# Attention's scores in two PSUM banks of two heads each, turned tokens and logits in a bank of their own

### Which function is being tuned?

```python
scale = HEAD_DIM ** (-0.5)
qkv = einsum('nchw,oc->nohw', layernorm_c(x), w_qkv)          # then a depthwise 3x3 convolution and rotary
attn = einsum('nahwe,nahwkle->nahwkl', q, kg) * scale         # each token against its 7x7 neighbours
attn = softmax(attn)
out = einsum('nahwp,nahwpe->nahwe', attn, vg)
x = x + einsum('nchw,oc->nohw', out, w_out) + b_out
t = layernorm_t(tokens(x))
router_logits = einsum('bsd,ed->bse', t, router_w) + bias
topk_p, topk_i = top_k(softmax(router_logits), 6)
# each choice gets a rank among the choices of its expert; ranks of 768 or more are dropped
x = tokens(x) + shared_ffn(t) + sum over the 6 choices of gate * expert_ffn(t)
```

### Which lines change?

The two heads of a unit now write their scores into two halves of one bank, and two banks take turns. TensorE waits once for each unit, until the unit two before has been masked; VectorE waits for both heads before it masks the first. The bank that comes free, `ps_r`, takes turned tokens, logits and ranks; `ps_x` keeps the spread and the projection. Waits between the two groups are gone. The projection gets a wait on its own predecessor (`x1_done`).

```diff
--- before.py
+++ after.py
@@ -439,10 +439,11 @@
         ended = sb("ended", [E, NB])
         be_f, br_f, slot_f, turn_f = sb("be_f", [1, NB]), sb("br_f", [1, NB]), sb("slot_f", [1, NB]), sb("turn_f", [1, 1])
         lists_f = sb("lists_f", [1, NB // 32, P // 32, 32])
-        ps_s = [ps(f"ps_s{b}") for b in range(3)]
+        ps_s = [ps(f"ps_s{b}") for b in range(2)]
         ps_t = [ps(f"ps_t{b}") for b in range(2)]
         ps_o = [ps(f"ps_o{b}") for b in range(2)]
-        ps_x = ps("ps_x")
+        ps_x, ps_r = ps("ps_x"), ps("ps_r")
+        HALF = CH // 2
 
         q_in = [sem(f"q_in{s}") for s in range(2)]
         q_tiled, widened = sem("q_tiled"), sem("widened")
@@ -535,10 +536,10 @@
                     if w == 0 and t == 0:
                         pe.wait_ge(strip_in[s % 2], 16 * (s // 2 + 1))
                         pe.wait_ge(q_tiled, NH * (s + 1))
+                    wait(pe, masked, 2 * (u - 1))
                     for a in range(2):
-                        m, h = 2 * u + a, 2 * (w % 2) + a
-                        wait(pe, masked, m - 2)
-                        nc.tensor.matmul(ps_s[m % 3][:, 0:KEYS].rearrange("p (r c) -> p r c", c=K_COLS), q_tile[s % 2][:, h, t, :],
+                        h = 2 * (w % 2) + a
+                        nc.tensor.matmul(ps_s[u % 2][:, a * HALF:a * HALF + KEYS].rearrange("p (r c) -> p r c", c=K_COLS), q_tile[s % 2][:, h, t, :],
                                          k[s % 2][:, h, :, FIRST_COL[t]:FIRST_COL[t] + K_COLS], start=True, stop=True).then_inc(scored, 1)
 
                 def turn_heads(u):
@@ -568,46 +569,38 @@
                     r = tokens_at(i, 5)
                     if r is not None:
                         pe.wait_ge(tn_done, r + 1)
-                        wait(pe, x1_done, min(r + 2, NT))
                         wait(pe, logits_read, r)
                         wait(pe, ranks_read, r - 1)
                         for c in range(CC):
                             at = slice(c * P, (c + 1) * P)
-                            last = nc.tensor.transpose(ps_x[:, at], tn[r % 2][:, at], ident)
+                            last = nc.tensor.transpose(ps_r[:, at], tn[r % 2][:, at], ident)
                         last.then_inc(tnT_done, 1)
                     r = tokens_at(i, 6)
                     if r is not None:
                         pe.wait_ge(tnT_copied, r + 1)
-                        nc.tensor.matmul(ps_x[:, 0:E], ones[0:1, :], rb[:, :], start=True, stop=False)
+                        nc.tensor.matmul(ps_r[:, 0:E], ones[0:1, :], rb[:, :], start=True, stop=False)
                         for c in range(CC):
-                            last = nc.tensor.matmul(ps_x[:, 0:E], tnT[:, c * P:(c + 1) * P], rw[:, c, :], start=False, stop=c == CC - 1)
+                            last = nc.tensor.matmul(ps_r[:, 0:E], tnT[:, c * P:(c + 1) * P], rw[:, c, :], start=False, stop=c == CC - 1)
                         last.then_inc(logits_done, 1)
                     r = tokens_at(i, 10)
                     if r is not None:
                         pe.wait_ge(taken_done, r + 1)
                         wait(pe, logits_read, r + 1)
                         wait(pe, ranks_read, r)
-                        nc.tensor.matmul(ps_x[:, P:P + E], k_sb[:, K_BEFORE:K_BEFORE + P], taken[:, :], start=True, stop=True)
-                        nc.tensor.matmul(ps_x[:, P + E:P + 2 * E], ones[:, :], taken[:, :], start=True, stop=True).then_inc(ranked, 1)
+                        nc.tensor.matmul(ps_r[:, P:P + E], k_sb[:, K_BEFORE:K_BEFORE + P], taken[:, :], start=True, stop=True)
+                        nc.tensor.matmul(ps_r[:, P + E:P + 2 * E], ones[:, :], taken[:, :], start=True, stop=True).then_inc(ranked, 1)
                     T = tile_at(i, 6)
                     if T is not None:
                         pe.wait_ge(widened, 2 * (T + 1))
                         wait(pe, heads_done, T)
                         if tokens_at(i, 3) is not None:
                             pe.wait_ge(x1_done, tokens_at(i, 3) + 1)
-                        if tokens_at(i, 7) is not None:
-                            pe.wait_ge(logits_read, tokens_at(i, 7) + 1)
-                        if tokens_at(i, 11) is not None:
-                            pe.wait_ge(ranks_read, tokens_at(i, 11) + 1)
                         nc.tensor.matmul(ps_x[:, :], k_sb[:, K_SAME:K_SAME + P], inv_wide[T % 2][:, :, :, :].rearrange("p h r c -> p (h r c)"),
                                          start=True, stop=True).then_inc(spread, 1)
                     r = tokens_at(i, 0)
                     if r is not None:
                         pe.wait_ge(heads_done, min(TILES_A_STRIP * (r // 4 + 1) + r % 4, NT))
-                        if tokens_at(i, 8) is not None:
-                            pe.wait_ge(logits_read, tokens_at(i, 8) + 1)
-                        if tokens_at(i, 12) is not None:
-                            pe.wait_ge(ranks_read, tokens_at(i, 12) + 1)
+                        wait(pe, x1_done, r)
                         for c in range(CC):
                             last = nc.tensor.matmul(ps_x[:, :], aoT[r // 4 % 2][:, c, 2 * (r % 4):2 * (r % 4) + 2, :], wo[:, c, :], start=c == 0, stop=c == CC - 1)
                         last.then_inc(projected, 1)
@@ -680,7 +673,7 @@
                     if r is not None:
                         act.wait_ge(tnT_done, r + 1)
                         wait(act, logits_done, r)
-                        nc.scalar.activation(tnT[:, :], ps_x[:, :], ACT.Copy).then_inc(tnT_copied, 1)
+                        nc.scalar.activation(tnT[:, :], ps_r[:, :], ACT.Copy).then_inc(tnT_copied, 1)
                     r = tokens_at(i, 7)
                     if r is not None:
                         act.wait_ge(nbig_done, r + 1)
@@ -710,10 +703,10 @@
                     kind = 3 * (0 if s == 0 else 2 if s == STRIPS - 1 else 1) + (0 if t == 0 else 2 if t == WINDOWS - 1 else 1)
                     for a in range(2):
                         m = 2 * u + a
-                        dve.wait_ge(scored, m + 1)
+                        dve.wait_ge(scored, 2 * u + 2)
                         wait(dve, exp_done, m - 3)
                         settled(dve, passed)
-                        nc.vector.tensor_tensor_reduce(score[m % 4][:, :], ps_s[m % 3][:, 0:KEYS], mask[:, kind, :], -SCALE, 3e38, ALU.add, ALU.min,
+                        nc.vector.tensor_tensor_reduce(score[m % 4][:, :], ps_s[u % 2][:, a * HALF:a * HALF + KEYS], mask[:, kind, :], -SCALE, 3e38, ALU.add, ALU.min,
                                                        low[:, m % 8:m % 8 + 1]).then_inc(masked, 1)
 
                 def tail(i):
@@ -744,12 +737,12 @@
                         wait(dve, routed_exp, r)
                         if 0 <= r - 1:
                             dve.wait_ge(ranked, r)
-                        nc.vector.tensor_copy(logit[:, :], ps_x[:, 0:E]).then_inc(logits_read, 1)
+                        nc.vector.tensor_copy(logit[:, :], ps_r[:, 0:E]).then_inc(logits_read, 1)
                     r = tokens_at(i, 10)
                     if r is not None:
                         dve.wait_ge(ranked, r + 1)
-                        nc.vector.tensor_tensor(rank[:, :], ps_x[:, P:P + E], counts[:, :], ALU.add)
-                        link(nc.vector.tensor_tensor(counts[:, :], counts[:, :], ps_x[:, P + E:P + 2 * E], ALU.add))
+                        nc.vector.tensor_tensor(rank[:, :], ps_r[:, P:P + E], counts[:, :], ALU.add)
+                        link(nc.vector.tensor_tensor(counts[:, :], counts[:, :], ps_r[:, P + E:P + 2 * E], ALU.add))
                         dve.sem_inc(ranks_read, 1)
                     r = tokens_at(i, 11)
                     if r is not None:
```

### Where does the old version spend its time?

One profiled execution on the slowest core, in us unless ns is written; L12 is line 12 of the kernel. 1 busy time (PEld: TensorE's weight loads), 2 busy tenths in 40 slices (PEclk: granted clock), 3 DMA queues, 4 the chain that ended last, 5 costly groups with the idle time before them and its releaser, 6 DMA issues. The chain is left out here.

```text
span 2834.6 us, 33986 instructions
## 1 busy us (share of the span) xinstructions
PE 2422.5 (85%) x7915; PEld 1274.7 (45%) x7916; DVE 1536.7 (54%) x2730; ACT 816.6 (29%) x1966; POOL 1349.2 (48%) x1428
## 2 busy tenths in 40 slices
PE   5668839244999999838999999999999999799999
PEld 3334314113777777523444444444444444344444
DVE  5988999984477777743222222222222222256675
ACT  2323313113755665301222222222222222211110
POOL 3000000000155555567666777667767666376554
PEclk8889969676999999959999999999999999999999
DMA  4044232046455543217875544565456655277665
GB/s 147 19 88 86 50 78 56 0 92 198 138 133 164 156 145 102 66 68 239 288 269 166 166 142 164 186 230 185 142 167 209 204 182 167 81 237 242 206 205 164
DMA packets 189040, 427.04 MB, mean 151 GB/s; under 512 B 38931, under 2 KB 68883, under 8 KB 179220
## 3 DMA queue, kind: packets, MB, share of 16 engines
q1 hardware_dynamic: 108436, 261.65, 30.5%
q0 software_dynamic: 49408, 107.66, 13.0%
q10 hardware_dynamic: 31104, 56.64, 5.3%
HBM read 301.39 MB, written 124.42 MB: 150 GB/s over the span
## 5 line engine op out<-in xcount | busy, mean ns | idle before, releaser
L1018 POOL DMA_INDIRECT xg<-tn_d,quarter x864 | 817.5, 946 | 352.4 <-issue 252.7
L1051 PE MATMUL ps_u<-w,xT 128*128 x1728 | 784.9, 597 | 28.8 <-DVE xT L1157 28.4
L1162 DVE TENSOR_TENSOR h<-sg,ps_u 128x256 f32<-128x256 f32 x216 | 91.0, 421 | 808.3 <-ACT sg L1105 808.3
L1051 PEld LDWEIGHTS ps_u<-w,xT 128*128 128x128 f32 x1728 | 312.9, 191 | 346.8 <-issue 346.2
L343 DVE SCALAR_TENSOR_TENSOR acc<-raw,tp,acc 128x4096 f32<-128x4096 f32 x96 | 430.3, 4485 | 48.9 <-ACT acc L274 45.5
L232 PE MATMUL ps_q<-xn,wt 128*128 128x512 f32 x768 | 351.3, 620 | 118.9 <-DMA wt<-in_w_qkv 112.7
L1069 PE MATMUL ps_y<-w,hT 128*128 x864 | 406.1, 592 | 1.5 <-ACT hT L1100 1.5
L849 POOL TENSOR_TENSOR xt<-xt,bo_all 128x512 f32<-128x512 f32 x32 | 41.3, 1290 | 613.9 <-DMA ids_d<-zeros 613.6
L232 PEld LDWEIGHTS ps_q<-xn,wt 128*128 128x128 f32 x768 | 153.2, 202 | 310.1 <-issue 188.4
L1253 POOL DMA_INDIRECT got<-rows_d,place x192 | 209.9, 1093 | 152.1 <-DVE o L1352 59.7
L1157 DVE STREAM_TRANSPOSE xT<-xg 128x512 f32<-128x512 f32 x216 | 238.9, 1106 | 44.9 <-DMA xg<-tn_d,quarter 27.1
(11 more groups left out here) (182 smaller groups left out, 2672.0 us busy)
## 6 DMA issues: line engine op xcount, KB each, us to landing
w<-in_experts SPq DMA_DIRECT2D x64, 1536.0 KB
rows_d<-y ACTq DMA_DIRECT2D x216, 256.0 KB
v<-v_win SPq DMA_DIRECT2D x64, 392.0 KB
v_win<-tmp SPq DMA_DIRECT2D x256, 56.0 KB
k<-k_d SPq DMA_DIRECT2D x8, 1792.0 KB, 12.3
xg<-tn_d,quarter POOLq DMA_INDIRECT x864
rows_d<-zero SPq DMA_DIRECT2D x10, 1024.0 KB, 12.1
xr<-in_x_tok SPq DMA_DIRECT2D x32, 256.0 KB, 2.8
```

The lines of the kernel that those rows point to most:

```text
L1018: nc.gpsimd.indirect_dma_start(out=xg[s][:, f, :], out_offset=None, in_=tn_d.rearrange("n (q c) -> (n q) c", q=QS), in_offset=bass.Indirec ...
L1051: last = nc.tensor.matmul(ps_u[s % 2][:, :], xT[s % 2][:, c * P:(c + 1) * P], w[:, bass.ds(slot, 1), c * 2 * F:(c + 1) * 2 * F].rearrange( ...
```

### What were the times without the change?

| what | value |
|---|---|
| time, median of 3 (lowest to highest) | 2836.02 us (2834.48 to 2836.86) |
| the profiled execution's own time | 2836.41 us |
| its span | 2834.6 us |
| TensorE busy (matmul) | 2422.5 us, 85% |
| VectorE busy | 1536.7 us, 54% |
| ScalarE busy | 816.6 us, 29% |
| GpSimd busy | 1349.2 us, 48% |
| first and last score matmul of attention | 682.2 and 1157.1 us |
| first and last turned tokens | 751.3 and 1225.6 us |

### What happened to the run time?

The kernel now needs 1.6% less time.

The changed kernel takes 2791.61 us (median; 2790.0 to 2796.64) beside 2836.44 us before (2834.48 to 2847.84): ratio 0.9841, 95% interval 0.9814 to 0.9869, 44.8 us faster. The forecast was 2798 us.

A forecast was written before the change was run, and what follows sets the result against it. The prediction took TensorE to set attention's pace, busy 91.4 of 100 us, idling only ahead of the turned tokens. About 27 tiles times 1.4 us is 38 us; 2836 minus 38 gives 2798 us, range 2784 to 2818 us.

The forecast's parts named there:

- That all of TensorE's idle time stood ahead of the turned tokens and that the change takes it away: Attention, 850 to 1100 us: TensorE idles 20.9 us, all ahead of the turned tokens, 1.4 us a tile; the change removes it.
- That the wait exists only because of the shared bank: Turned tokens' wait on x1_done, VectorE's projection read: exists only because both use one bank; 1.55 us idle in the timeline.
- 27 tiles at 1.4 us, 38 us: Attention's steady part: about 27 of the 32 tiles each save 1.4 us of TensorE idling, 38 us in all.
- The drain counted as nothing: The drain at the end of attention, after the steady part: no gain counted.
- That VectorE's wait for both heads costs nothing, since a delay of 0.4 us still fits ahead of the projection: VectorE's first mask waits for the second head's matmuls, about two of 0.33 us; about 0.4 us delay fits before projection.
- That the third score bank was not needed because the unit two before is masked well ahead: Attention scores: third bank not needed, as the unit two before is masked well ahead; TensorE idled 0.0 us before scores.
- That VectorE reads the projection late because of its long list of small operations: VectorE's projection read, 911.22 to 911.91, comes late because a long list of small routing operations stands before it.
- That some of the gain may come back as a wait because VectorE's list fills a shorter period: Steady attention: some gain may return as a wait elsewhere, since VectorE's list fills a shorter period; no separate size given.

The follow-up runs named there:

- score part alone: Kernel before with two score banks of two heads each and VectorE waiting for both heads; shared bank and its old waits kept: 2860.3 us, ratio 1.0079.

### Why was the prediction right, and what it mis-sized?

**The main cause is the wait that forced the turned tokens (TensorE's transposes of the normalised tokens) to stand behind VectorE's read of the projection, because both used one PSUM bank.** With the second bank and without that wait the kernel takes 2791.6 us; with the wait alone put back it took 2885.2 us; put back with TensorE kept busy ahead of it, so that its clock stays up, 2845.1 us. At full clock the wait is therefore worth 53.5 us in the changed kernel. That is more than the 44.8 us gained, because VectorE's later masks, the other half of the change, make this wait longer than it was before (about 16.6 us a tile with it, 16.1 us before).

- *That all of TensorE's idle time stood ahead of the turned tokens and that the change takes it away:* right. The 20.9 us of idling in 250 us went to 0.0, and a tile from 16.1 to 14.7 us. The other dropped waits, put back, left the kernel at 2793.5 us.
- *That the wait exists only because of the shared bank:* right, and it has to be taken away by a bank, not by leaving out the wait: the four pieces of the turned tokens fill all 512 columns of the bank, and VectorE reads the projection from the same 512. The Trainium skill, "PSUM — Partial Sum Buffer", section "PSUM bank collisions raise a hardware error", says to guard PSUM with semaphores by bank and quadrant, more simply by bank, and not by address. No run here lets two engines into one bank at once, so none shows that.
- *27 tiles at 1.4 us, 38 us:* the size is right for the stretch of the scores, which became 38.9 us shorter in the trace, but two misses cancel in it, which is luck. TensorE waited ahead of the turned tokens only 26 times in that stretch, for 34.4 us in all. The rest is busy time: 438.4 us there before, 433.6 us after, for as many instructions. Where TensorE does not wait, the turned tokens start at 912.99 us, 0.17 us before the record of the turned probabilities ends (912.56 and 0.60); 26 such overlaps would be 4.4 us (an estimate from these rows).
- *The drain counted as nothing:* this is the term that was mis-sized. From the last score to the last turned tokens it went from 68.5 to 64.5 us. In the traces the drain is 4.0 us of the 39.8 us gained, and the forecast's 38 us stands beside 44.8 us between the medians.
- *That VectorE's wait for both heads costs nothing, since a delay of 0.4 us still fits ahead of the projection:* right for the changed kernel, but for a narrower reason than it gave. It looked only at the projection. The later masks also delay VectorE's read of the projection, on which the turned tokens waited in the kernel before: with this one wait added there, the idle time there went from mostly 1.2 to 1.6 us to mostly 1.1 or 1.8 us, the mean clock from 1.00 to 0.96, and the kernel took 2863.4 us, 27 us more than before. The score part alone took 2860.3 us. In the changed kernel the delay is harmless because the turned tokens no longer wait for that read, and the waits on it that remain cost TensorE 0.0 us from 850 to 1100 us. So the halves do not add up: the score part alone costs 26 us, both together gain 45 us.
- *That the third score bank was not needed because the unit two before is masked well ahead:* right with two heads in each bank, where TensorE waits 0.0 us ahead of the scores. With two banks of one head it waited 6.2 us in 250 us for masks, and the kernel took 2807.1 us, 15.5 us more. So the room for the heads counts; two banks of two heads did as well as three of one (2860.3 beside 2863.4 us, both with the later masks in the kernel before).
- *That VectorE reads the projection late because of its long list of small operations:* true of the rows, but the forecast left out that some of these operations were held. One of six elements a partition took 1.85 us in the tile it shows; the last section has the rows.
- *That some of the gain may come back as a wait because VectorE's list fills a shorter period:* it did not. VectorE is busy 88 of 100 us instead of 74, and TensorE 100.

### What carries over to other kernels?

Where an in-order engine idles ahead of one instruction, ask whether the wait guards data or only a shared buffer; if it is a buffer, look for one that two small users can share. A change that buys a buffer by delaying another engine a little has to be judged together with what it buys: alone it may hit the very wait that it is meant to remove. And read the granted clock before a longer wait is priced by its length, since a short idle time can be followed by many microseconds at half speed.

### What did the hardware show that was not expected?

**Idle times under 2 us can bring TensorE's clock down.** With the wait on VectorE's read put back into the changed kernel, TensorE idled 1.83 us once every two tiles, and in the case shown its clock was 0.50 to 0.53 for the next 10 us at a busy share of 100%; the mean clock was 0.85 to 0.88 from 800 to 1100 us. With an extra matmul of about 1.0 us in the idle time the clock was 1.00 and the kernel 40 us faster, doing more work. The length of one idle time does not decide by itself: the kernel before idled 1.2 to 1.7 us nearly every tile, and 1.84 us once, at a clock of 1.00. With only VectorE's wait for both heads added to the kernel before, the clock stayed at 1.00 behind an idle time of 1.83 us (to 818.10 us) and fell to 0.50 behind the next, of 1.82 us (to 834.72 us). What decides is left open.

**A tiny VectorE instruction can be held for the length of GpSimd's work.** In the kernel before, this is the timeline of VectorE and GpSimd where VectorE falls behind in each tile:

```profile
904.93 1.29 POOL L849 TENSOR_TENSOR xt<-xt,bo_all 128x512 f32<-128x512 f32 x1
...
905.54 1.85 DVE L776 TENSOR_SCALAR fits<-slots_of 128x6 f32<-128x6 f32 x1
...
906.16 1.19 POOL L868 TENSOR_TENSOR inv_wide<-k_sb,inv 128x256 f32<-128x256 f32 x2
...
907.42 0.17 DVE L777 TENSOR_TENSOR gates<-gate,fits 128x6 f32<-128x6 f32 x1
```

Six elements a partition take 1.85 us and end at 907.39, 0.04 us after GpSimd's work at 907.35. In each of the nine tiles between 850 and 1000 us this instruction ends 0.03 or 0.04 us after a GpSimd record does: six times after the addition, having taken 0.83 or 0.84 us, and three times after the two products. After the change VectorE meets GpSimd at other instructions, and the timeline has a 384-element product there, whose mean in the kernel before was 559 ns:

```profile
910.59 2.76 DVE L784 TENSOR_TENSOR chosen<-k_sb,experts_of 128x384 f32<-128x384 f32 x1
...
911.05 1.30 POOL L842 TENSOR_TENSOR xt<-xt,bo_all 128x512 f32<-128x512 f32 x1
...
912.28 1.53 POOL L861 TENSOR_TENSOR inv_wide<-k_sb,inv 128x256 f32<-128x256 f32 x2
```

It ends at 913.35, 0.46 us ahead of GpSimd's work at 913.81, so here the ends do not meet. By line, the instruction that was held before is now short:

```profile
L769 DVE TENSOR_SCALAR fits<-slots_of 128x6 f32<-128x6 f32 x18 | 2.6, 142 | 0.0
```

The Trainium skill, "SBUF — State Buffer", section "Who interferes with whom", says that VectorE and GpSimd share a pair of ports and that the one that comes second can be blocked for a whole instruction. The six ends behind the addition agree; in the tile shown VectorE stood through three instructions of GpSimd, and after the change its product started ahead of the addition (910.59 against 911.05), so these rows do not show who came first. The 1.7 us that the small instruction lost before (1.85 less 0.14) are more than the 1.55 us that TensorE idled in that tile, so moving GpSimd's work might have removed that idle time as well. That is argued from the rows and was not tried.
